# First attention of a gated attention stack: row transfers on GpSimd's queue, one transfer per stack, ones written by ScalarE, second pieces made earlier

### What is the reference?

```python
# B, S, D = 4, 512, 128; HEADS = 16, DIM_HEAD = 8, LATENT = 32
xn = layernorm(x)
q = (xn @ Wq + bq).reshape(B, S, H, Dh)
latent = xn @ Wl + bl
k = (latent @ Wk + bk).reshape(B, S, H, Dh)
v = (latent @ Wv + bv).reshape(B, S, H, Dh)
attn = softmax(einsum('bihd,bjhd->bhij', q, k) * Dh ** -0.5, axis=-1)
s = einsum('bhij,bjhd->bihd', attn, v).reshape(B, S, D) @ Wo + bo
out = x + s * silu(ffn_stack(xn))     # ffn_stack: six layers, unchanged
```

### Which lines change?

- The scratch holds eight blocks: query pieces 0, 1, 2, 0, 1, and key pieces 0, 1, 2. The query pieces are written in two transfers (three blocks and two blocks).
- The query stack is one transfer of 72 rows on SyncE's queue: group p of 24 rows starts at block p, so that it holds the pieces p, p + 1 and p + 2. The key stack is one transfer of 72 rows on ScalarE's queue, which reads the same 24 rows three times.
- The transfers of the rows of maxima are issued by GpSimd, ahead of its own work for the batch; its loop over the batches is unrolled.
- ScalarE writes the rows of ones of both key stacks, in place of GpSimd.
- Query, latent, key and pieces of batch 1 come ahead of the maxima of batch 0 on TensorE and VectorE, and not between them.
- `FIRST` is 2 and not 6: the maxima of the next batch start at the third unit, and 2 pairs of them are left behind the last unit, where there were 6. The products with Wo of groups 0 to 2 now follow these pairs.

```diff
--- before.py
+++ after.py
@@ -114,7 +114,7 @@
         wq0_sb = w1_sb[:, 512:640]
         wk0_sb, wv0_sb, wl0_sb = w2_sb[0:LAT, 0, :], w2_sb[0:LAT + 1, 1, :], w2_sb[:, 2, 0:LAT]
         s_dram = nc.dram_tensor("scored_out", [128, T], f32, kind="Internal").ap()
-        scratch = nc.dram_tensor("piece_scratch", [2, 3, 128, 512], bf16, kind="Internal").ap()
+        scratch = nc.dram_tensor("piece_scratch", [8, 128, 512], bf16, kind="Internal").ap()
 
         X = ctx.enter_context(nc.psum_tensor("X", [128, 2048], f32))
         Y = ctx.enter_context(nc.psum_tensor("Y", [128, 2048], f32))
@@ -130,7 +130,7 @@
 
 
         ld_x, ld_k, ld_c, ld_w0 = [sem(f"ld_x{q}") for q in range(4)], sem("ld_k"), sem("ld_c"), sem("ld_w0")
-        init_v, init_p = sem("init_v"), sem("init_p")
+        init_v, init_p, init_a = sem("init_v"), sem("init_p"), sem("init_a")
         i_var, i_rstd, i_xn, i_tr, i_xT = (sem(n) for n in ("i_var", "i_rstd", "i_xn", "i_tr", "i_xT"))
         dv = sem("dv")
 
@@ -167,12 +167,12 @@
 
 
 
-        FIRST = 6
+        FIRST = 2
         SINGLES = 2 * (32 - FIRST)
         top_slots = (bank(X, 0, 2), bank(X, 2, 2), bank(Y, 0, 2))
 
         INIT = 9
-        ONES, KEYS, PADS = (2, 5), (1, 4), 3
+        ONES, PADS = (1, 3), 2
         NEWTON = 3
         LINKS = 2 + 3 * NEWTON
         VSTEPS = 3 + 3 * NEWTON
@@ -243,17 +243,17 @@
             def stack_q(b):
                 sp.wait_ge(a_pc, 2 * b + 1)
                 if b:
-                    sp.wait_ge(a_st, 192 * b)
-                sp.dma_start(scratch[0].rearrange("c p t -> p c t"), pieces[:, 0]).then_inc(a_scrq, 16)
+                    sp.wait_ge(a_st, 32 * b)
+                for c, n in ((0, 3), (3, 2)):
+                    sp.dma_start(scratch[c:c + n].rearrange("c p t -> p c t"), pieces[:, 0, 0:n]).then_inc(a_scrq, 16)
                 sp.wait_ge(a_pc, 2 * b + 2)
-                sp.dma_start(scratch[1].rearrange("c p t -> p c t"), pieces[:, 1]).then_inc(a_scrk, 16)
-                sp.wait_ge(a_scrq, 16 * b + 16)
+                sp.dma_start(scratch[5:8].rearrange("c p t -> p c t"), pieces[:, 1]).then_inc(a_scrk, 16)
+                sp.wait_ge(a_scrq, 32 * b + 32)
                 if b >= 2:
                     sp.wait_ge(a_sT, 32 * b - 32)
-                for c in range(3):
-                    for p in range(3):
-                        sp.dma_start(qst[b % 2][24 * p + 8 * c:24 * p + 8 * c + 8, :, :],
-                                     scratch[0, p].rearrange("(r h) t -> r h t", h=H)).then_inc(a_st, 16)
+                src = scratch[0]
+                sp.dma_start(qst[b % 2][0:72, :, :], bass.AP(src.tensor, src.offset,
+                             [[8 * H * S, 3], [H * S, 24], [1, H * S]])).then_inc(a_st, 16)
 
             def save_s(b):
                 sp.wait_ge(a_out, b + 2)
@@ -345,14 +345,14 @@
             def l0_top(b, par, n):
                 h, q = n // 4, n % 4
                 if n == 0:
-                    pe.wait_ge(a_st, 192 * b + 192)
+                    pe.wait_ge(a_st, 32 * b + 32)
                 if n >= 2:
                     pe.wait_ge(a_mx, 64 * b + n - 1)
                 mm(bank(Y, n % 2), qst[par][0:72, h, 128 * q:128 * q + 128], kst[par][0:72, h, :]).then_inc(a_s, 1)
 
             def l0_top2(b, par, m, first):
                 if m == 0:
-                    pe.wait_ge(a_st, 192 * b + 192)
+                    pe.wait_ge(a_st, 32 * b + 32)
                 if m >= 3:
                     pe.wait_ge(a_mx, 64 * b + 2 * m - 4)
                 for n in (2 * m, 2 * m + 1):
@@ -427,8 +427,9 @@
                 l0_pv(b, 7, 1)
                 for m in range(SINGLES // 2, 32):
                     l0_top2(b + 1, 1 - par, m, SINGLES // 2)
-                    if 27 < m:
-                        l0_out(b, m - 28) if m < 31 else l0_v(b + 1)
+                for g in range(3):
+                    l0_out(b, g)
+                l0_v(b + 1)
                 l0_out(b, 3)
                 l0_rows(b + 1)
 
@@ -436,14 +437,11 @@
             l0_latent(0)
             l0_key(0)
             l0_v(0)
+            l0_query(1)
+            l0_latent(1)
+            l0_key(1)
             for m in range(32):
                 l0_top2(0, 0, m, 0)
-                if m == 8:
-                    l0_query(1)
-                if m == 11:
-                    l0_latent(1)
-                if m == 14:
-                    l0_key(1)
             l0_rows(0)
             for b in range(B - 1):
                 l0_step(b)
@@ -804,6 +802,12 @@
             def copy(o, i):
                 return act.activation(o, i, ACT.Copy)
 
+            def ones(k):
+                act.activation(kst[k][64:96, :, :], mean128[64:96, 0:1].unsqueeze(2).broadcast_to([32, H, S]), ACT.Copy,
+                               scale=128.0).then_inc(init_a, 1)
+
+            act.wait_ge(ld_k, 16)
+            ones(0)
             act.sem_inc(a_out, 1)
             act.sem_inc(s_saved, 16)
             for q in range(4):
@@ -819,18 +823,13 @@
 
             def stack_k(b):
                 if b < 2:
-                    act.wait_ge(init_p, KEYS[b])
+                    act.wait_ge(init_a, b + 1)
                 act.wait_ge(a_scrk, 16 * b + 16)
                 if b >= 2:
                     act.wait_ge(a_sT, 32 * b - 32)
-                for c in range(3):
-                    act.dma_start(kst[b % 2][24 * c:24 * c + 24, :, :],
-                                  scratch[1].rearrange("c (r h) t -> (c r) h t", h=H)).then_inc(a_st, 16)
-
-            def top_rows(b):
-                act.wait_ge(a_mr, b + 1)
-                for p in range(3):
-                    act.dma_start(qst[b % 2][72 + p:73 + p, :, :], mrows[16 * p:16 * p + 16, :]).then_inc(a_mrow, 16)
+                src = scratch[5]
+                act.dma_start(kst[b % 2][0:72, :, :],
+                              bass.AP(src.tensor, src.offset, [[0, 3], [H * S, 24], [1, H * S]])).then_inc(a_st, 16)
 
             def l0_raw(b, g):
                 act.wait_ge(a_pv, 8 * b + 2 * g + 2)
@@ -861,9 +860,9 @@
             l0_latent(0)
             stack_k(0)
             l0_latent(1)
+            ones(1)
             stack_k(1)
             for b in range(B):
-                top_rows(b)
                 l0_exps(b)
 
             def query(i, p):
@@ -1093,7 +1092,7 @@
             def l0_piece(b, t, c):
                 src = (qf, kf)[t]
                 if b and c == 0:
-                    v.wait_ge((a_scrq, a_scrk)[t], 16 * b)
+                    v.wait_ge((a_scrq, a_scrk)[t], (32 * b, 16 * b)[t])
                 steps[0] = 6 * t + 1 + 2 * c
                 link(v.tensor_copy(pieces[:, t, c, :], src), lo, 12 * b)
                 if c < 2:
@@ -1156,9 +1155,8 @@
                         l0_key(b + 2)
                     if on and 20 < u < 24:
                         l0_piece(b + 2, 1, u - 21)
-                l0_top2(b + 1, range(SINGLES // 2, 29), SINGLES // 2)
+                l0_top2(b + 1, range(SINGLES // 2, 32), SINGLES // 2)
                 l0_group(b, 3)
-                l0_top2(b + 1, range(29, 32), SINGLES // 2)
                 l0_v(b + 1)
                 l0_rows(b + 1)
 
@@ -1171,6 +1169,10 @@
             l0_key(0)
             l0_pieces(0, 1)
             l0_v(0)
+            l0_query(1)
+            l0_pieces(1, 0)
+            l0_key(1)
+            l0_pieces(1, 1)
             v.wait_ge(ld_c, 32)
             v.tensor_copy(identb[:], ident).then_inc(init_v, 1)
             for g in range(4):
@@ -1181,13 +1183,7 @@
             v.tensor_copy(mask_sb[:, 512:1024], mask_f[:, 0:512]).then_inc(init_v, 1)
             v.memset(mask_sb[:, 0:W], NEG).then_inc(init_v, 1)
             v.memset(rk_row[:], 1.0).then_inc(init_v, 1)
-            l0_top2(0, range(0, 9), 0)
-            l0_query(1)
-            l0_pieces(1, 0)
-            l0_top2(0, range(9, 15), 0)
-            l0_key(1)
-            l0_pieces(1, 1)
-            l0_top2(0, range(15, 32), 0)
+            l0_top2(0, range(32), 0)
             l0_rows(0)
             for b in range(B - 1):
                 l0_step(b)
@@ -1416,15 +1412,20 @@
                 n += 1
                 pool.wait_ge(init_p, n)
 
-            fill(kst[0][64:96, :, :], 1.0)
             fill(latA[0][32:64, :], 1.0)
             fill(V32[:, :, :, DH:32], 1.0)
-            fill(kst[1][64:96, :, :], 1.0)
             fill(latA[1][32:64, :], 1.0)
             fill(xs[64:128, :, 0:1], 0.0)
             pool.sem_inc(xs_zero, 1)
             pool.wait_ge(init_v, INIT)
-            with pool.Fori(0, B) as b:
+
+            def top_rows(b):
+                pool.wait_ge(a_mr, b + 1)
+                for p in range(3):
+                    pool.dma_start(qst[b % 2][72 + p:73 + p, :, :], mrows[16 * p:16 * p + 16, :]).then_inc(a_mrow, 16)
+
+            for b in range(B):
+                top_rows(b)
                 for g in range(4):
                     pool.wait_ge(a_rec, 4 * b + g + 1)
```

### Where does the old version spend its time?

One profiled execution on the slowest core, in us unless ns is written; L12 is line 12 of the kernel. 1 busy time (PEld: TensorE's weight loads), 2 busy tenths in 40 slices (PEclk: granted clock), 3 DMA queues, 4 the chain that ended last, 5 costly groups with the idle time before them and its releaser, 6 DMA issues.

```text
span 2097.2 us, 80865 instructions
## 1 busy us (share of the span) xinstructions
PE 1865.5 (89%) x35624; PEld 965.2 (46%) x35624; DVE 1601.3 (76%) x2523; ACT 1410.1 (67%) x2530; POOL 1085.1 (52%) x314
## 2 busy tenths in 40 slices
PE   1667868878999999999999999989999999999986
PEld 0111112135555554555554555545555555555553
DVE  5756648168888898788887898879888888889873
ACT  0032535667777777788786887768877778778772
POOL 3000000067675765667574856666665757576640
PEclk7577779799999999999999999999999999999998
DMA  4333030000000000010000100000000000000001
GB/s 88 56 83 61 13 59 6 2 16 4 3 18 18 11 6 13 4 33 9 8 13 3 34 8 8 13 4 19 23 8 13 4 18 18 13 3 13 3 3 61
DMA packets 27774, 41.51 MB, mean 20 GB/s; under 512 B 2505, under 2 KB 24392, under 8 KB 26568
## 3 DMA queue, kind: packets, MB, share of 16 engines
q1 hardware_dynamic: 26584, 31.14, 5.9%
q10 hardware_dynamic: 816, 4.92, 1.5%
HBM read 30.61 MB, written 5.24 MB: 17 GB/s over the span
## 4 chain that ended last, share of the span: by engine, by line
PE 74%; issue 21%; DVE 2%; ACT 1%; POOL 1%; DMA 0%; SPq 0%; POOLq 0%; ACTq 0%; DVEq 0%
PE Y L308 45%; PE X L308 28%; POOL big L1430 1%; ACT big L904 0%; ACT big L805 0%; DVE rstd L1057 0%; DVE big L1233 0%; DVE big L1242 0%; DMA big<-x 0%; PE Y L314 0%; ACT big L889 0%; PE X L796 0%; DMA scored_out<-rot_sb 0%; DVE big L1100 0%; DVE rot_sb L1098 0%
## 5 line engine op out<-in xcount | busy, mean ns | idle before, releaser
L1438 POOL TENSOR_TENSOR big<-big,rot_sb 128x2048 f32<-128x2048 f32 x96 | 438.7, 4570 | 551.4 <-ACT big L805 551.4
L308 PE MATMUL X<-big 64*32 64x64 f32 (+3 forms) x24900 | 514.2, 220 | 102.8 <-DMA big<-mrows 41.8
L308 PEld LDWEIGHTS X<-big 64*32 64x32 f32 (+2 forms) x24900 | 393.8, 120 | 331.0 <-issue 225.2
L904 ACT ACTIVATE big<-big,negb,rn 128x64 f32<-128x64 f32 x1536 | 523.8, 432 | 3.7 <-DVE negb L1211 3.4
L805 ACT ACTIVATE big<-Y 128x1024 f32<-128x1024 f32 (+1 forms) x352 | 307.6, 884 | 204.5 <-PE Y L308 168.0
L1447 POOL TENSOR_TENSOR big<-big 128x2048 f32<-128x2048 f32 x96 | 435.1, 4557 | 0.0
L308 PE MATMUL Y<-xs,slab 128*128 128x512 f32 x768 | 390.2, 632 | 21.0 <-issue 18.0
L1233 DVE TENSOR_TENSOR big<-Y,rot_sb 128x1024 f32<-128x1024 f32 x192 | 234.5, 1221 | 40.1 <-ACT big L805 39.9
L1242 DVE STREAM_SHUFFLE big<-big 128x2048 f32<-128x2048 f32 x96 | 249.5, 2598 | 0.0
L848 ACT ACTIVATE big<-X 128x1024 f32<-128x1024 f32 x128 | 128.5, 1023 | 169.7 <-PE X L308 168.9
L308 PE MATMUL Y<-slab,xs 128*32 128x128 f32 x6144 | 202.5, 276 | 27.4 <-issue 19.4
(11 more groups left out here) (107 smaller groups left out, 1860.1 us busy)
## 6 DMA issues: line engine op xcount, KB each, us to landing
slab<-qkv SPq DMA_DIRECT2D x12, 768.0 KB, 4.4
big<-piece_scratch SPq DMA_DIRECT2D x36, 128.0 KB
big<-piece_scratch ACTq DMA_DIRECT2D x12, 384.0 KB
piece_scratch<-rot_sb SPq DMA_DIRECT2D x8, 384.0 KB, 2.5
w_sb<-w SPq DMA_DIRECT2D x6, 341.0 KB
wo_sb<-wo SPq DMA_DIRECT2D x12, 128.0 KB, 2.1
wo_sb<-wo SPq DMA_DIRECT2D x24, 64.0 KB, 2.3
big<-x SPq DMA_DIRECT2D x4, 256.0 KB, 3.6
```

Source lines behind the costliest of these rows:

```text
L308: return pe.matmul(o, l, r, start=start, stop=stop, **k)
L904: n = act.activation(seg, seg, ACT.Exp, bias=negb[:, p, w:w + 1], scale=rn[:, par, p, w:w + 1])
L1438: pool.tensor_tensor((uq, uk)[t].rearrange("p (b t) -> p b t", b=B), (qE, kE)[t].rearrange("p (b t) -> p b t", b=B), rot_sb[:, 2 * t + 1:2 ...
```

### How long did it take before?

| | us |
|---|---|
| median of three runs | 2101.67 (2097.66 to 2108.49) |
| the profiled execution, its own time | 2099.04 |
| its span in the profile | 2097.2 |
| TensorE busy | 1865.5 (89%) |
| VectorE, ScalarE, GpSimd busy | 1601.3, 1410.1, 1085.1 |
| last matmul of the first attention starts | 422.67 |
| TensorE's waits, 0 to 420 us, for the small transfers from `mrows` | 41.8 in four waits, the longest 13.3 |
| TensorE's waits, 0 to 420 us, for stacks | 33.1 in one wait |
| ScalarE's issue of the row transfers of batch 0, and the first matmul that needs them | 112.08, 124.33 |
| VectorE busy, 30 to 64 us | 6.78 |
| granted clock of TensorE, 64 to 106 us / 200 to 290 us | 0.58 / 0.78 |

### What did the forecast say?

The prediction took TensorE's waits for transfers, and then VectorE's maxima, to set the pace in the first attention; layers behind only shift. Its terms, 5 + 7 + 6 + 10 - 2, gave 26 us less: 2076 us, range 2064 to 2089.

### Faster or slower?

New time over old: 0.9966, so close to no change.

The changed kernel takes 2091.61 us (median of 14 runs, 2086.25 to 2098.34); the kernel before, in 14 runs, 2098.16 us. The ratio is 0.9966 with a 95% interval of 0.9952 to 0.9979: 7 us less, where 26 us were predicted. The profiled execution took 2088.2 us.

The account below looks back on a forecast made before the run.

Parts of the forecast that it names:

- 72 rows also go to 12 engines, 20 us for the first pair of stacks.: First stack transfers: the busiest DMA engine moves 12 rows in 20 us, not 15 in some 25: 5 us less.
- 5 us were to be saved twice: Batches 1 and 2: the stack becomes the limit and takes about 21 us, not 26.9: 5 us less each.
- strongest way to slower: Stack transfers on fewer engines, small rows alternating with 16 KB rows: three stacks 10 us later each, 2120 us; slower 0.03.
- On GpSimd's queue the rows of maxima pass the stack.: Rows of maxima, behind the key stack in ScalarE's queue, pass it on GpSimd's: an estimated 6 us saved in batch 0.
- GpSimd's issue: Issuing the rows of maxima from GpSimd may cost 1 us more per batch.
- The pieces of batch 1 move into the first wait: 7 us less.: Batch 0's maxima: the second batch's pieces move into TensorE's wait for the first stacks, 7 us less.
- FIRST = 2 (the maxima of the next batch from the third unit on): no gain in sum.: Tail behind the last unit 2 to 3 us shorter, hidden by the stack in two of three steps; interleaved part longer.
- 5 + 7 + 6 + 10 - 2 = 26: Whole kernel: first stacks 5, pieces 7, batch 0's rows 6, batches 1 and 2 10, less 2: 26 us less.

### Why was the prediction wrong: the single transfer ran on three engines?

**Main cause.** By the prediction the change saved 26 us; by the medians it saved 7 (2098.16 to 2091.61 us). The main cause is that each stack of 72 rows, written as one transfer whose outermost dimension counts 3, was moved by 3 DMA engines. With nothing changed but the order of the source's dimensions, 24 outermost and then 3, it ran on 12 engines, and the kernel took 2047.80 us, 0.9744 of the kernel before (0.9727 to 0.9760), where the change had 0.9966. The number of packets shows it: 75 for one stack (72 rows and 3 closing ones, one for each engine), and 84 with the dimensions swapped.

The Trainium skill states this in "DMA: Bandwidth & Descriptors", section "Why a DMA increments its semaphore by 16 and not by 1": a transfer uses the largest number of engines up to 16 that divides the slowest dimension (other than 1) of both access patterns. By that rule, a source that counts 3 against 72 partitions gives 3 engines, 24 against 72 gives 12, and a transfer of 24 rows to 24 partitions gives 12. The trace agrees: 75, 84 and, for a stack in three transfers of 24 rows, 108 packets are 72 rows and 3, 12 and three times 12 closing ones.

**"72 rows also go to 12 engines, 20 us for the first pair of stacks."** This is the step that failed. The number of engines was read rightly from the packets of the kernel before (8 for 8 rows, 12 for 24 rows), but carried over to a transfer whose source has an outermost count of 3. On three engines a pair takes 31.2 us from the key stack's issue, 4.3 more than the 26.9 before and not 5 less. In the later batches, too, 5 us were to be saved twice. Instead the way from the start of one batch to the start of the next was 0.7, 3.3 and 7.0 us longer than before; of the 7.0 a part is TensorE's granted clock, 0.82 where it was 0.91. With FIRST = 2 the maxima ask for the stack at the third unit, and found it missing for 6.9 and 6.1 us. That the stack becomes the limit there had been predicted; its time had not.

The prediction had named this as its strongest way to slower: fewer engines for the one transfer, and small rows that take turns with rows of 16 KB, at 10 us for each of three stacks, 2120 us in all (30 us more, less the 7 of the pieces, would be some 2125). Both halves of the mechanism came, but the price was 4.3 us on the first pair, and what the other parts gained kept the kernel from being slower: with the old nine and three transfers put back and all else of the change kept, it took 2079.49 us, 0.9900 of the kernel before (0.9870 to 0.9929).

**The size of the term with 12 engines was too cautious.** 20 us had been worked out from 25 us for 15 rows on the busiest engine. On 12 engines a pair landed in 14.1 us, at 1.09 us a row; in the nine transfers of 8 rows beside three of 24 a row lasted 1.83 us. At 1.09 us, 15 rows would have taken 16 us. So the old split was slow by more than its uneven shares, and the forecast would have missed with 12 engines as well: 26 us less were predicted, and 52 were measured with them (2099.75 to 2047.80 us), the gain of the ones (below) among them. What else slowed the old split was not isolated. The Trainium skill, "SBUF — State Buffer", section "Door 1: The DMA port swizzle", says that 4 neighbouring partitions share a port, and that a transfer to four of them approaches about 27 GB/s. An estimate by it is 54 GB/s for a transfer to 8 neighbouring partitions, and 22 us for nine of 128 KB one after the other; the trace has 24 us for the nine, beside the key stack's rows. No run here varied the partitions alone, so this stays a possible reason.

**"On GpSimd's queue the rows of maxima pass the stack."** Wrong as well, and shown by itself: with GpSimd issuing these small transfers and nothing else changed, the kernel took 0.9998 of the time before (0.9970 to 1.0026), and the waits were 12.6, 12.6 and 11.1 us in batches 0 to 2, where they had been 12.7, 11.8 and 13.3. The packets show why: the rows go out as 48 packets of 1 KB and 48 closing ones, which is three transfers over all 16 engines. In batch 1 of the changed kernel 78 of the 96 were done within 2 us of the first. The other 18, as many as three of 16 engines have, took up to 9.6 us; in batch 3, without a stack, all 96 took 1.2 us. Another queue is no other engine. The Trainium skill says in "DMA: Bandwidth & Descriptors", section "Queues, rings and completion order", that every engine takes the queues it has work for in turn; these packets agree. Where the stacks were quick (one transfer, 24 outermost) the wait in batch 1 was 5.8 us. So the 5.6 us that the change saved in batch 0, of 6 predicted, came from the second stack having gone ahead, and not from the queue. GpSimd's issue had been put at up to 1 us more per batch; with no stack under way, in batch 3, TensorE waited 4.24 us for the rows from GpSimd's queue and 4.02 from ScalarE's.

**"The pieces of batch 1 move into the first wait: 7 us less."** Right: the maxima of batch 0 took 37.5 us and not 45.3, which is 7.8 less.

**What had not been seen: the ones.** That ScalarE writes them was left without a term. GpSimd's fill of the second key stack's ones (9.74 to 16.66 us) had held a VectorE instruction for 6.95 us that takes 0.17 without it, and VectorE's statistics head the whole chain. With the ones moved to ScalarE alone, the key stack was issued 7.1 us earlier, the first stacks were there 6.5 us earlier, and the kernel took 0.9962 of the time (0.9936 to 0.9988). In the change this hid the slow transfer: its key stack was issued 8.0 us earlier and the pair landed 3.7 us earlier. The other 0.9 us of the 8.0 lie mostly behind the write of the key pieces, 2.6 us from its issue to the stack's where it was 3.4; no run isolates them. The Trainium skill, "SBUF — State Buffer", section "Who interferes with whom", says that a tensor_scalar on VectorE can enter modes that need the pair of ports shared with GpSimd, and that whichever of the two issues first has the pair for its whole instruction while the other stands still. The trace agrees: the fill started just ahead (9.74 against 9.75 us), and VectorE's instruction ended with it (16.66 and 16.70).

**"FIRST = 2 (the maxima of the next batch from the third unit on): no gain in sum."** It held with the slow stacks, as far as the intervals tell. With FIRST = 6 and the rest of the change, slow transfers included, the waits at the third unit were gone, but from the issue of the key stack to the start of the next batch it was 28.4 and 28.3 us and not 23.3 and 23.4, with six pairs of maxima behind the last unit in place of two. That kernel took 2088.84 us, 0.9947 of the kernel before (0.9931 to 0.9964), against 0.9966 (0.9952 to 0.9979). With quick stacks FIRST = 2 was not tried against FIRST = 6.

**The sum.** Predicted: 5 + 7 + 6 + 10 - 2 = 26. In the profiles, up to the end of the first attention: 3.7 for the first stacks (issued 8.0 earlier, 7.1 of them as with the ones alone, less 4.3 for the slow transfer), 7.8 for the pieces, 5.6 for the rows of batch 0, -11.0 in batches 0 to 2, and 4.6 in batch 3 at a granted clock of 0.89 and not 0.79, 10.7 in all. The medians, over 14 executions each, say 6.6.

### What carries over to other kernels?

Before transfers are merged into one, look at the outermost count of the source: here a count of 3 gave 3 DMA engines and a count of 24 gave 12, and swapping these two dimensions was worth 44 us. The number of closing packets in the view of the queues told the engines used: with 3 closing packets 3.0 rows were under way on average, with 12 it was 11.5. A small transfer that must be quick gained nothing here by a queue of its own while large rows occupied the same engines (0.9998 of the time); make the large one quick, or send it at another time. And in a chain that starts with VectorE, look for an instruction many times longer than its twins: it may be GpSimd that holds it.

### What did the runs show of the hardware?

- A row of 16 KB lasts 0.65 us with 3 engines at work (25 GB/s each), 1.05 to 1.23 us with 12, and 1.7 to 2.0 us in the mixture of transfers of 8 and 24 rows (means of a stack, first pair). So each row went faster with fewer engines; yet 12 engines moved the first query stack in 6.8 us and the pair in 13.6, first row to last, where three engines took 31.2 for the pair.
- A fill of ones (bf16) on GpSimd of 6.9 us held a VectorE instruction on 16 elements a partition for its whole length.
- The same code behind the first attention took 1668 to 1682 us from profile to profile, and batches of the same kernel ran at granted clocks from 0.79 to 0.91. Differences of 5 us are read better at the marks of the timeline than at the end.
